# Routing and combining stages on raw rows, with the layer norm applied to the product

### Which function is being tuned?

```python
# end of the first mixture, start of the convolutions ("combining stage")
x = x + ffn0(layernorm(x))                 # ffn0: weighted sum of two experts' result rows
h = layernorm(x) @ (W1 @ W2)               # the kernel has merged the two products
table1 = dis[:, None] * h                  # gathered by the first convolution
# ... two convolutions ...
# start of the second mixture ("second routing")
z = where(z >= 0, z, slope * z)            # z = dis * acc + bias
x = x + z
logits = layernorm(x) @ gate_w + gate_b    # gate_w: 256 x 8
expert = argmax(softmax(logits));  position in the expert's list by a running count
```

### Which lines change?

In both stages TensorE turns and multiplies the raw rows. Mean and deviation come afterwards, by `(x - mean) * rstd @ w = rstd * (x @ w - mean * colsum(w))`, with `colsum(w)` from a product with a matrix of ones. In the second routing `x + z` is made pair by pair, with the statistics of the pair before in between, and the 25 products of 8 columns stay in one PSUM tile until five wide operations make the logits of all nodes. In the combining stage a pair can be turned once its rows are summed; VectorE adds `-mean * colsum`, and ScalarE multiplies by `rstd * dis`. Loops of both stages are written out.

```diff
 # combining stage
+            def turn(i):                                   # TensorE
+                pe.wait_ge(s_new, i * 2 + 2)
+                wait(pe, s_xT, i - 1)
+                for k in range(4):
+                    at = (i * 4 + k) * P
+                    ins = nc.tensor.transpose(ps_t[i % 2][:, k * P:(k + 1) * P], m.x[:, at:at + P], m.ident[:])
+                ins.then_inc(s_turn, 1)
+            def product(i):
+                pe.wait_ge(s_xT, i + 1)
...
+                wait(pe, s_mid, i - 3)
...
+            for g in range(GROUPS):                        # ScalarE
+                for i in range(g * GP, (g + 1) * GP):
+                    act.wait_ge(s_turn, i + 1)
+                    wait(act, s_h, i - 3)
+                    nc.scalar.activation(xT[i % 4][:], ps_t[i % 2][:], ACT.Copy).then_inc(s_xT, 1)
                 act.wait_ge(s_var, g + 1)
                 nc.scalar.activation(cx.sd[:], cx.var[:], ACT.Sqrt).then_inc(s_sd, 1)
-                for k in range(GP):
-                    project.copy(act, g * GP + k, (q + k) % 2)
+                for i in range(g * GP, (g + 1) * GP):
+                    act.wait_ge(s_mid, i + 1)
+                    for t in (i * 2, i * 2 + 1):
+                        acc = m.acc[:, t * D:(t + 1) * D]
+                        n = t - g * GT
+                        ins = nc.scalar.activation(acc, acc, ACT.Copy, scale=gain[g % 2][:, n:n + 1])
+                    ins.then_inc(s_post, 1)
...
-                        ins = v.tensor_scalar(project.row[p][:, n, :], m.x[:, bass.ds((g * GT + col) * D, D)],
-                                              cx.mean[:, col:col + 1], cx.rstd[:, col:col + 1], ALU.subtract, ALU.mult)
...
-            ins = nc.vector.tensor_scalar(m.acc[:, bass.ds(t * D, D)], project.ps_h[p][:, j, :], m.dis[:, bass.ds(t, 1)],
-                                          None, ALU.mult)
+                for i in range(g * GP, (g + 1) * GP):      # VectorE
+                    dve.wait_ge(s_h, i + 1)
+                    for j in range(2):
+                        t, n = i * 2 + j, i * 2 + j - g * GT
+                        ins = v.scalar_tensor_tensor(m.acc[:, t * D:(t + 1) * D], sums[:], minus[:, n:n + 1],
+                                                     ps_h[i % 4][:, j, :], ALU.mult, ALU.add)
+                    ins.then_inc(s_mid, 1)
 # second routing
-            sp.wait_ge(s_x, 1)
+            sp.wait_ge(s_new, PAIRS)
...
-            with dve.Fori(0, TL // ZT) as i:
-                for j in range(ZT):
-                    ins = v.scalar_tensor_tensor(acc, acc, m.dis[:, bass.ds(t, 1)], gbias[:], ALU.mult, ALU.add)
-                v.scalar_tensor_tensor(xt, acc, 0.0, xt, ALU.max, ALU.add)
-                for j in range(ZT):
-                    ins = v.scalar_tensor_tensor(zn[:, j * D:(j + 1) * D], m.acc[:, bass.ds((i * ZT + j) * D, D)], 0.0,
-                                                 slope[:], ALU.min, ALU.mult)
-                v.tensor_tensor(xt, xt, zn[:], ALU.add).then_inc(s_zx, 1)
-            row_stats(nc, dve, ch, cx, m.x, s_var, s_sd, 0)
...
-            project.vector(dve, ch, make, post, 0)
-            dve.wait_ge(project.s_post, TL // 2)
+            linear(0)
+            for i in range(PAIRS):
+                if i + 1 < PAIRS:
+                    linear(i + 1)
+                bend(i)
+                if i:
+                    measure(i - 1)
+                dve.wait_ge(s_bend, i + 1)
+                v.tensor_tensor(two(m.x, i), two(m.x, i), zn[i % 2][:].rearrange("p t d -> p (t d)"), ALU.add).then_inc(s_new, 1)
+            ch.at(0, 1)
+            ch.link(measure(PAIRS - 1))
+            ch.end(1)
+            finish_stats(nc, dve, ch, cx, s_var, s_sd, 0)
+            dve.wait_ge(s_raw, PAIRS)
...
+            ch.link(v.tensor_copy(sums[:], ps_sums[:]))
+            ch.link(v.tensor_tensor(r.tmp[:], over(cx.mean[:]), by_expert(sums[:]), ALU.mult))
+            ch.link(v.tensor_tensor(r.logits[:], ps_raw[:], r.tmp[:], ALU.subtract))
+            ch.link(v.tensor_tensor(r.logits[:], r.logits[:], over(cx.rstd[:]), ALU.mult))
+            ch.link(v.tensor_tensor(r.logits[:], r.logits[:], by_expert(bias[:]), ALU.add))
             route(nc, dve, ch, m, r, 1, CAPACITY, MT1, m.out1, s_z, s_ez, s_both, s_prefix)
```

More of the change, by code:

```diff
@@ L896 @@
 WIDE = D + 4
-ZT = 10
-assert TL % ZT == 0
 CT = 5
@@ L1814, in combine_and_project @@
         b1 = cx.sb("b1", [P, DC])
[L1815 to L1819, removed]
+        sums = cx.sb("sums", [P, D])
+        minus = cx.sb("minus", [P, GT])
+        gain = [cx.sb(f"gain{q}", [P, GT]) for q in range(2)]
+        xT = [cx.sb(f"xT{q}", [P, 4 * P]) for q in range(4)]
+        ps_t = [cx.pb(f"ps_t{p}", [P, 4 * P]) for p in range(2)]
+        ps_h = [cx.pb(f"ps_h{q}", [P, 2, D]) for q in range(4)]
+        s_wt, s_w1T, s_both, s_whole = cx.sem("wt"), cx.sem("w1T"), cx.sem("both"), cx.sem("whole")
+        s_ones, s_sums = cx.sem("ones"), cx.sem("sums")
         s_w, s_list, s_store = cx.sem("w"), cx.sem("list"), cx.sem("store")
@@ L1822, in combine_and_project @@
         s_var, s_sd, s_ch = cx.sem("var"), cx.sem("sd"), cx.sem("ch")
+        s_new, s_turn, s_xT, s_h = cx.sem("new"), cx.sem("turn"), cx.sem("xT"), cx.sem("h")
+        s_mid, s_post = cx.sem("mid"), cx.sem("post")
         block = stack.enter_context(nc.Block())
[L1825 to L1830, removed]
+        PAIRS, GROUPS = TL // 2, TL // GT
         @block.sync
@@ L1840, in _ @@
             store_pairs(sp, m.table1, lambda i: m.acc[:, bass.ds(i * (2 * D), 2 * D)].rearrange("p (t d) -> p t d", d=D),
-                        project.s_post, s_store)
+                        s_post, s_store)
             sp.wait_ge(s_list, 16)
@@ L1851, in _ @@
             for j in range(DC):
-                for c in range(DC):
-                    ins = nc.tensor.transpose(ps_wt[:, j, c * P:(c + 1) * P], w1[:, c, j * P:(j + 1) * P], m.ident[:])
+                for k in range(DC):
+                    ins = nc.tensor.transpose(ps_t[0][:, (j * DC + k) * P:(j * DC + k + 1) * P], w1[:, k, j * P:(j + 1) * P],
+                                              m.ident[:])
             ins.then_inc(s_wt, 1)
             for j in range(DC):
-                nc.tensor.matmul(ps_b[:], b1[:, j:j + 1].to_broadcast([P, P]), w2[:, j, :], start=j == 0, stop=j == DC - 1)
+                nc.tensor.matmul(ps_h[1][:, 0, :], b1[:, j:j + 1].to_broadcast([P, P]), w2[:, j, :], start=j == 0,
+                                 stop=j == DC - 1)
             pe.wait_ge(s_w1T, 1)
-            for c in range(DC):
+            for k in range(DC):
                 for j in range(DC):
-                    ins = nc.tensor.matmul(ps_w[:, c, :], w1T[:, j, c * P:(c + 1) * P], w2[:, j, :], start=j == 0,
+                    ins = nc.tensor.matmul(ps_h[0][:, k, :], w1T[:, j, k * P:(k + 1) * P], w2[:, j, :], start=j == 0,
                                            stop=j == DC - 1)
@@ L1863, in _ @@
             pe.wait_ge(s_whole, 1)
-            project.tensor(pe)
+            for k in range(DC):
+                ins = nc.tensor.matmul(ps_h[2][:, 0, :], m.ones_f[:], w[:, k, :], start=k == 0, stop=k == DC - 1)
+            ins.then_inc(s_ones, 1)
+            def turn(i):
[5 more added lines that the diff above has]
+                ins.then_inc(s_turn, 1)
@@ new lines, in product @@
+            def product(i):
+                pe.wait_ge(s_xT, i + 1)
+                if i < 4:
+                    pe.wait_ge(s_sums, 1)
+                wait(pe, s_mid, i - 3)
+                for k in range(4):
+                    ins = nc.tensor.matmul(ps_h[i % 4][:, k // DC, :], xT[i % 4][:, k * P:(k + 1) * P], w[:, k % DC, :],
+                                           start=k % DC == 0, stop=k % DC == DC - 1)
+                ins.then_inc(s_h, 1)
+            for g in range(GROUPS):
+                turn(g * GP)
+                for i in range(g * GP + 1, (g + 1) * GP):
+                    turn(i)
+                    product(i - 1)
+                product((g + 1) * GP - 1)
@@ L1866, in _ @@
         @block.scalar
         def _(act):
-            def group(g, q):
+            act.wait_ge(s_wt, 1)
+            nc.scalar.activation(w1T[:].rearrange("p j d -> p (j d)"), ps_t[0][:], ACT.Copy).then_inc(s_w1T, 1)
+            act.wait_ge(s_both, 1)
+            nc.scalar.activation(m.gb12[:], ps_h[1][:, 0, :], ACT.Copy)
+            nc.scalar.activation(w[:], ps_h[0][:], ACT.Copy).then_inc(s_whole, 1)
+            act.wait_ge(s_ones, 1)
+            nc.scalar.activation(sums[:], ps_h[2][:, 0, :], ACT.Copy).then_inc(s_sums, 1)
@@ L1884, in _, with group @@
             ch = Chain(dve, s_ch)
[L1885 to L1891, removed]
+            def group(g):
                 for s in range(2):
@@ L1896, in group @@
                             t = g * GT + (s * CT + n)
[L1897 to L1900, removed]
+                            xt = m.x[:, t * D:(t + 1) * D]
```

(133 more changed lines are left out.)

### What did one profiled run look like?

The page is one execution under the profiler, slowest core; times in us unless marked ns, Lnnn a source line. Parts: engine busy times, 40 slices in busy tenths (PEclk is TensorE's granted clock), DMA queues, the critical chain, the costliest instruction groups (busy, mean ns, idle before and its releaser), DMA issues. The chain is left out here.

```text
span 6232.3 us, 107773 instructions
## 1 busy us (share of the span) xinstructions
PE 4887.4 (78%) x22991; PEld 3369.0 (54%) x22992; DVE 3142.3 (50%) x9249; ACT 1744.5 (28%) x4001; POOL 4095.7 (66%) x4266
## 2 busy tenths in 40 slices
PE   5689978888887659999747877878688787844799
PEld 3433357777776649999733333333233333314698
DVE  7677755555554741111174555554555555565354
ACT  0036745555554225555410000000100000001454
POOL 5777767777775777777757777777577777731111
PEclk8789989999999559999976676565566656655899
DMA  6100034444446431111243333334433333334210
GB/s 203 43 1 1 1 91 107 108 107 108 107 108 77 146 103 36 38 36 38 73 132 105 105 105 104 105 105 101 120 105 105 105 105 105 105 48 148 74 35 25
DMA packets 302600, 541.13 MB, mean 87 GB/s; under 512 B 97035, under 2 KB 201705, under 8 KB 301840
## 3 DMA queue, kind: packets, MB, share of 16 engines
q0 software_dynamic: 184336, 395.71, 24.7%
q1 hardware_dynamic: 102880, 130.25, 6.3%
q10 hardware_dynamic: 15264, 13.90, 0.6%
HBM read 443.44 MB, written 97.84 MB: 87 GB/s over the span
## 5 line engine op out<-in xcount | busy, mean ns | idle before, releaser
L851 PE MATMUL conv_ps_o<-all_big 128*128 128x256 f32 x3520 | 1778.1, 616 | 491.6 <-DMA all_big<-table,all_big 243.2
L523 POOL DMA_INDIRECT all_big<-table,all_big x1760 | 1666.8, 947 | 617.3 <-issue 535.5
L851 PEld LDWEIGHTS conv_ps_o<-all_big 128*128 128x128 f32 x3520 | 794.3, 277 | 1475.0 <-DVE all_big L862 1140.1
L871 DVE TENSOR_TENSOR all_big<-all_big,conv_ps_o 128x256 f32 x1760 | 741.1, 421 | 1093.4 <-PE conv_ps_o L851 991.0
L538 POOL DMA_INDIRECT all_big<-table,all_big x928 | 885.5, 954 | 327.4 <-issue 253.0
L197 POOL DMA_INDIRECT list_b<-first_place_b x831 | 808.1, 972 | 318.5 <-issue 261.1
L670 ACT ACTIVATE all_big<-all_big 128x128 f32<-128x128 bf16 x928 | 493.7, 602 | 323.1 <-PE att_ps_o L624 322.9
L197 POOL DMA_INDIRECT list_a<-all_big x425 | 419.6, 987 | 178.2 <-issue 133.1
L862 DVE TENSOR_SCALAR all_big<-all_lane_row,all_big 128x128 f32<-128x128 f32 x1760 | 525.8, 299 | 14.7 <-issue 14.6
L624 PE MATMUL att_ps_o<-all_big 128*128 128x257 f32 x1856 | 480.5, 404 | 32.5 <-DVE all_big L785 30.7
L785 DVE SCALAR_TENSOR_TENSOR all_big<-all_big,att_ps_o 128x257 f32 x464 | 224.2, 483 | 374.3 <-ACT all_big L686 152.2
(11 more groups left out here) (345 smaller groups left out, 6337.4 us busy)
## 6 DMA issues: line engine op xcount, KB each, us to landing
all_big<-table,all_big POOLq DMA_INDIRECT x2688, 2.8
slots<-all_big SPq DMA_DIRECT2D x1, 13568.0 KB
ea_x<-slots SPq DMA_DIRECT2D x106, 128.0 KB
results<-ea_y ACTq DMA_DIRECT2D x106, 128.0 KB
list_b<-first_place_b POOLq DMA_INDIRECT x831, 2.1
table<-all_big SPq DMA_DIRECT2D x50, 256.0 KB
all_big<-in_e0w SPq DMA_DIRECT2D x1, 8192.0 KB
all_big<-in_e0w SPq DMA_DIRECT2D x2, 4096.0 KB, 16.8
```

Of the source, the lines that this page charges most:

```text
L523: pool.indirect_dma_start(out=rows[s][:, j, :], out_offset=None, in_=table, in_offset=bass.IndirectOffsetOnAxis(ap=records[:, u * G + j, 0 ...
L851: ins = nc.tensor.matmul(ps_o[p][:], onehot[p][:, j, :], rows[s][:, j, :], start=j == 0, stop=j == G - 1)
L871: v.tensor_tensor(acc, acc, ps_o[s % 2][:], ALU.add).then_inc(s_acc, 1)
```

### How long did it take before?

| | before |
|---|---|
| median of 3 runs | 6242.56 us |
| the profiled execution's own time | 6233.99 us |
| its span in the trace | 6232.3 us |
| TensorE busy | 4887.4 us (78%) |
| VectorE busy | 3142.3 us (50%) |
| ScalarE busy | 1744.5 us (28%) |
| GpSimd busy | 4095.7 us (66%) |
| mean granted TensorE clock | 0.786 |
| first `x + z` operation to first routing operation | 5543.85 to 5698.62 us |
| combining stage, first addition to last product scaled | 3120.23 to 3267.50 us |
| GpSimd idle before gathers of that stage because VectorE still used the buffer | 12.8 us in all |

### What was predicted before the run?

The prediction took the second routing's serial chain, on the path to the last experts, as the bound. 6242.6 less 63 (routing), plus 8 (scatter), less 14 (combining stage) made 6174 us, range 6150 to 6203.

### Did it help?

New time over old: 0.9877, so faster.

| | before | after |
|---|---|---|
| median of 4 runs | 6240.74 us (6237.19 to 6244.80) | 6161.61 us (6160.90 to 6163.08) |
| ratio, 95% interval | | 0.9877 (0.9865 to 0.9889) |
| profiled execution: span | 6232.3 us | 6159.4 us |
| VectorE busy | 3142.3 us | 3106.6 us |
| ScalarE busy | 1744.5 us | 1767.9 us |

The account below looks back on a forecast made before the run.

Parts of the forecast that it names:

- main cause: Second routing: TensorE's projection works under VectorE instead of behind it; logits after 92 us, not 154.8, 63 us less.
- Cost of a pair: Second routing, VectorE: two linear operations, three double-width ones and two statistics, together 3.4 us, or 85 us for 25 pairs.
- TensorE would hide: Second routing: TensorE needs 2.5 us a pair even at half clock, so its work hides under VectorE's.
- What the scatter loses: Second routing: row scatter overlaps output and weight traffic by some 23 us; estimated 8 us lost.
- The combining stage: Combining stage: shorter tail and fewer GpSimd buffer waits give about 14 us on the way to the convolution.
- own two items: Combining stage: last gathered half to last scaled pair from 27.4 to 18 us; GpSimd's 12.8 us of buffer waits may halve.
- turning done under the sums: Combining stage: reason given for estimating 18 us, not 27.4, between the last gathered half and the last scaled pair.
- The rival on ScalarE: Combining stage: in-order ScalarE makes each of five groups 42 us instead of 28.5, 67 us come back; slower had chance 0.02.
- the slow time it named: Whole kernel: about 6258 us, if 67 us come back through ScalarE and the scatter loses the whole 23 us.

### Why was the prediction right, and which of its steps missed?

**Direction, range and main cause.** The forecast was 6174 us (6150 to 6203), 68 us under before; measured were 6161.6 us, 79 us under. The main cause is the one named: in the second routing TensorE's turning and multiplying, 62 us at half clock, went from behind VectorE's work to under it. First sum to first routing operation fell from 154.8 to 87.9 us. With that part changed alone, on another chip, the kernel took 6170.5 us against 6231.8. With TensorE held back to the last sum, and all else as in the change, the same stretch took 145.4 us, so overlap makes 57.5 of the 66.8 us that this stretch lost.

**Cost of a pair.** The prediction built VectorE's pair from the rows of before, 3.4 us, and put the logits at 92 us. Measured were 3.25 us a pair and 87.9 us. Most of the miss is the statistics: 0.38 us each in the old loop, 0.33 from one to the next when written out, 2.5 us over 50 tiles. That TensorE would hide at 2.5 us a pair held: a pair takes VectorE 3.25 us, and with TensorE held back its 25 pairs took about 61.4 us, 2.5 each.

**What the scatter loses.** The forecast was 8 us lost where scatter and the output and weight traffic overlap. The scatter went from 64.0 to 72.9 us, so 8.9. With the output copy taken out, the traffic ended before the scatter needed its first buffer back, and it took 64.0 us again: the mechanism is shown. The Trainium skill, "DMA: Bandwidth & Descriptors", section "Queues, rings and completion order", says that each DMA engine goes round its queues packet by packet. The trace agrees as far as it can: scattered rows still landed while the DMA share was 1.03, only later. The four buffers came round in 8.4 us there and in 5.1 us without the traffic.

**The combining stage.** Forecast 14 us, measured 15.2 by the traces; with this part changed alone the kernel took 17.3 us less. The forecast's own two items, 27.4 to 18 us in the tail and half of 12.8 us of buffer waits, add up to 15.8 and not to 14. The tail, from the last half-group's first sum to the last scaling, was 17.7 us, as forecast. GpSimd's waits for buffers fell from 12.8 to 4.4 us, by two thirds and not by half, but its gathers took 3 us longer in all (99.2 us against 96.3), which the forecast didn't have; their cause is open.

The reason was right in part only. The prediction said the tail shrinks since "turning done under the sums" leaves less behind them. With turning held back until a whole group was summed, the stage still took 8.5 us less than before, and only 6.6 us more than the whole change. So overlap with the sums is 6.6 of the 15.2 us. The rest came with the new form itself: TensorE needn't wait for statistics and normalized rows, VectorE writes no normalized rows, and ScalarE does the last scaling. In the last group turning began 11.7 us after the last half-group's first sum before, and 4.2 us after it with turning held back. These parts weren't tried apart.

**The rival on ScalarE.** The prediction feared that ScalarE, in order, would make each group 42 us long. That didn't come: the second half-groups' sums begin 26 to 28 us apart, where they began 27 to 30 us apart before. (By its own terms, 6174 + 67 + 15, the slow time it named is 6256 us and not 6258.) TensorE did start the last group at a granted clock of 0.50, but so it did before. Yet the order does cost something, at another place than the one named. The root of the variances stands behind the group's five copies; VectorE waited 16.0 us in all for it. With the root behind the third copy these waits fell to 3.2 us, and the stage from 158.1 to 150.6 us in one execution; 2.6 us of that are shorter gathers, which may have another cause. The Trainium skill, "PSUM — Partial Sum Buffer", section "Engine vs sequencer instructions", calls ScalarE's queue strictly first in, first out. By that rule the root can't pass the copies, and the trace agrees: the variances were ready at 3240.1, the root began at 3243.6, as the fifth copy ended (3243.11 and 0.60 us).

**What the terms leave over.** With every term as measured, 66.8 - 8.9 + 15.2 gives 73 us, and the two spans differ by 72.9. The medians differ by 79.1 us, with 69 to 84 in the interval. The 6 us between the two belong to no stage that was seen: the profiled execution of before was itself 6.8 us faster than that kernel's median (6233.99 against 6240.74 us).

### What carries over to other kernels?

Where a matrix product waits for a row's mean and deviation, multiply the raw row and correct the product: the statistics then leave the path between vector engine and TensorE, and the product can run under the work that makes the rows, even at half clock. Before crediting a gain to overlap, hold the other engine back and measure: here it was 57.5 of 66.8 us in one stage, and overlap with the sums was 6.6 of 15.2 in the other. A small operation of an in-order engine that another engine waits for belongs where its input is ready, not behind a batch of copies.

### What did the runs show of the hardware?

- TensorE's granted clock stayed at 0.50, that is 1.2 GHz, through the whole projection of the second routing, before and after. With TensorE held back to the last sum its row shows 61.25 us busy of 61.40, and still 0.50. In the last group of the combining stage turning a pair took 1.12 us for the first pair after an idle time, at a granted 0.50, and 0.60 us for the last one, at 1.00 (2.4 GHz). A busy row of the profile doesn't show that the clock is up.
- With four scatter buffers and the DMA engines full (share 1.03), one turn of the ring took 8.4 us (fifth send at 5650.12, ninth at 5658.53), against 5.1 us (four sends of 1.27 us) without the traffic.
- GpSimd's 100 gathers took 96.3 us in all with the combining stage as before and 98.6 to 99.5 us with it changed, but 96.6 us with the root taken earlier. What lengthens them wasn't tried.
